# Attention and FFN layer on one core: weight maxima a quarter later, raw weight loads behind a chunk's first tile turn, first x tiles in two loads

**Profile.** How to read it: one execution, slowest core, us unless ns; L and a number is a source line. 1 busy time by engine, 2 the same in 40 slices (tenths; PEclk the granted TensorE clock), 3 DMA queues, 4 the chain that set the end, 5 groups by cost and what they waited for, 6 DMA issues and landing times.

```text
span 2143.6 us, 46393 instructions
## 1 busy us (share of the span) xinstructions
PE 2120.4 (99%) x13016; PEld 1145.5 (53%) x13016; DVE 1764.7 (82%) x4086; ACT 1619.1 (76%) x2346; POOL 1163.6 (54%) x619
## 2 busy tenths in 40 slices
PE   7999999999999999999999999999999999999999
PEld 4455555555555555555555555555555555555555
DVE  7688778878888888888888888888888888888876
ACT  6777777777777777777777777777777777777644
POOL 3555555555555565555556555565555555555400
PEclk9999999999999999999999999999999999999999
DMA  7998888888998888888888888888988889898621
GB/s 177 188 162 159 157 157 158 162 154 158 161 161 158 158 163 156 161 161 162 157 162 161 155 162 160 164 156 156 167 152 160 159 160 158 158 164 157 123 60 39
DMA packets 1201900, 330.09 MB, mean 154 GB/s; under 512 B 1125232, under 2 KB 1201328, under 8 KB 1201840
## 3 DMA queue, kind: packets, MB, share of 16 engines
q1 hardware_dynamic: 1197696, 325.16, 80.2%
q10 hardware_dynamic: 4144, 4.19, 0.6%
HBM read 49.28 MB, written 4.26 MB: 25 GB/s over the span
## 4 chain that ended last, share of the span: by engine, by line
PE 95%; DVE 2%; SPq 1%; DMA 1%; ACT 1%; issue 0%; POOL 0%; DVEq 0%; ACTq 0%; POOLq 0%
PE o_ps L601 30%; PE s_ps L585 30%; PE u_ps L563 15%; PE u_ps L575 8%; PE u_ps L613 4%; PE o_ps L613 4%; PE s_ps L660 3%; PE o_ps L782 1%; PE u_ps L782 1%; SPq L327 0%; DVE stage L1424 0%; DVE mx L1221 0%; ACT prob L815 0%; DMA wo_raw<-w_out 0%; DMA w_raw<-w_qkv 0%
## 5 line engine op out<-in xcount | busy, mean ns | idle before, releaser
L502 POOL TENSOR_TENSOR p_hl<-prob,p_hl 128x1024 f16<-128x1024 f32 x512 | 1090.8, 2131 | 838.2 <-ACT p_hl L824 838.2
L815 ACT ACTIVATE prob<-s_ps,nbias,cst 128x1024 f32<-128x1024 f32 x512 | 616.1, 1203 | 397.2 <-DVE nbias L1223 395.6
L1221 DVE TENSOR_REDUCE mx<-s_ps 128x1 f32<-128x1024 f32 x512 | 625.9, 1222 | 275.9 <-PE s_ps L585 269.6
L601 PE MATMUL o_ps<-pT,v 128*128 128x512 f16 x3072 | 746.2, 379 | 2.9 <-DMA pT<-p_hl 2.9
L585 PE MATMUL s_ps<-kT,qT 128*128 128x512 f16 x3072 | 746.8, 379 | 0.1
L824 ACT CAST p_hl<-prob 128x1024 f16<-128x1024 f32 x512 | 535.1, 1045 | 44.8 <-ACT prob L815 1.3
L601 PEld LDWEIGHTS o_ps<-pT,v 128*128 128x128 f16 x3072 | 300.1, 98 | 366.0 <-issue 4.5
L585 PEld LDWEIGHTS s_ps<-kT,qT 128*128 128x128 f16 x3072 | 295.0, 98 | 306.5 <-issue 0.7
L563 PE MATMUL u_ps<-xnT,w_hl 128*128 (+1 forms) x1518 | 370.3, 380 | 3.1 <-DVE acc L1248 3.1
L563 PEld LDWEIGHTS u_ps<-xnT,w_hl 128*128 128x128 f16 x1518 | 148.5, 98 | 183.1 <-issue 4.6
L575 PEld LDWEIGHTS u_ps<-w_hl,xnT 128*128 (+1 forms) x3048 | 180.8, 98 | 29.7
(11 more groups left out here) (121 smaller groups left out, 1570.5 us busy)
## 6 DMA issues: line engine op xcount, KB each, us to landing
w_raw<-w_qkv SPq DMA_DIRECT2D x132, 192.0 KB, 2.8
pT<-p_hl SPq DMA_TRANSPOSE x1024, 3.2
wo_raw<-w_out SPq DMA_DIRECT2D x64, 128.0 KB, 2.7
stage<-rows SPq DMA_DIRECT2D x64, 128.0 KB, 3.9
out<-acc SPq DMA_DIRECT2D x15, 256.0 KB, 2.1
acc<-x ACTq DMA_DIRECT2D x1, 2944.0 KB, 12.1
rows<-cst SPq DMA_DIRECT2D x64, 1.0 KB, 3.3
xnT<-stage SPq DMA_TRANSPOSE x47, 2.5
```

The lines of the kernel that those rows point to most:

```text
L502: nc.gpsimd.tensor_tensor(p_hl[:, i, LO, :], prob[:, i, :], p_hl[:, i, HI, :], ALU.subtract).then_inc(p_lo, 1)
L601: mm = nc.tensor.matmul(o_ps[c_par][:, :], v[:, par, a, t * P:(t + 1) * P], pT[:, c_par, b, t, :], start=m == 0, stop=m == len(PV) - 1)
L815: nc.scalar.activation(prob[:, i, :], s_ps[i % 2][:, :], ACT.Exp, bias=nbias[:, c:c + 1], scale=col(EXP_SC + head_par), accum_out=rsum[:, ...
L1221: nc.vector.reduce_max(mx[:, c:c + 1], s_ps[i % 2][:, :], X).then_inc(s_max, 1)
```

**Starting point.**

| | us |
|---|---|
| median time | 2146.33 |
| the profiled execution's own time | 2145.78 |
| its span in the profile | 2143.6 |
| TensorE busy, whole span | 2120.4 (99%) |
| TensorE busy of 0 to 14 us | 1.06 |
| TensorE busy of 14 to 25 us | 10.38 |
| TensorE busy of 25 to 45 us | 19.29 |
| TensorE busy of 45 to 60 us | 13.81 |
| TensorE busy of 60 to 75 us | 13.98 |
| TensorE busy of 75 to 95 us | 16.90, granted clock 0.91 |
| TensorE busy of 95 to 1000 us | 905.00, granted clock 1.00 |
| TensorE busy of 1000 to 2000 us | 1000.00, granted clock 1.00 |
| VectorE, ScalarE, GpSimd busy | 1764.7 (82%), 1619.1 (76%), 1163.6 (54%) |

**Reference program.**

```
x = x + attn(layernorm(x), w_qkv, w_out)     # x (4, 1024, 256), 16 heads of 128
x = x + ffn(layernorm(x), w1, w2, w3)        # 704 hidden, weights rounded to -1, 0, 1

qkv    = x @ w_qkv                            # all in float32
logits = einsum('bkpsd,bktd->bkpst', q, k) * 128 ** -0.5
attn   = softmax(logits)
out    = einsum('bkpst,bktd->bkpsd', attn, v) @ w_out
hidden = sigmoid(x @ q(w1).T) * (x @ q(w2).T)
y      = hidden @ q(w3).T
```

**Patch.** Three things move. The first four x tiles are loaded in two pieces, each with its own semaphore, and the four `bn_aggr` come ahead of the first `w_maximum`. On SyncE the raw loads of an even chunk come behind the turns of its tile 0; `values_out` comes between the two turns of tile 3 and `values_in` behind the turns of the next chunk's tile 0; the six `ffn_half` loads come at the end of chunks 0 and 2 of the first body, three each, where they came at the end of chunks 0 and 1. On VectorE `w_maximum` goes from tile step 2 to tile step 3 of an even chunk, behind `v_low`.

```diff
 # SyncE, body
-                    if r % 2 == 0 and not (last and r == 2):
-                        sp.wait_ge(ident_set, 1)
-                        sp.wait_ge(w_split, n + 2)
-                        if not (first and r == 0):
-                            sp.wait_ge(wo_split, n)
-                        raw_load(1 - r // 2, (n + 3) % H)
-                        raw_wo(1 - r // 2, (n + 1) % H)
...
                         turn_high((r + 1) % 2, i)
+                        if i == 3 and maxima:
+                            sp.wait_ge(ident_set, 1)
+                            sp.wait_ge(w_max, n + 2)
+                            if pre and r == 2:
+                                sp.wait_ge(sum_in, 16)
+                            values_out(rows_of(z, 2), both(W_MAX, z), max_out[z])
...
                         turn_low((r + 1) % 2, i)
...
-                        if i == 2 and maxima:
+                        if i == 0 and maxima:
                             sp.wait_ge(ident_set, 1)
-                            sp.wait_ge(w_max, n + 2)
-                            if pre and r == 2:
-                                sp.wait_ge(sum_in, 16)
-                            values_out(rows_of(z, 2), both(W_MAX, z), max_out[z])
-                        if i == 3 and maxima:
+                            sp.wait_ge(w_split, n + 2)
+                            if not (first and r == 0):
+                                sp.wait_ge(wo_split, n)
+                            raw_load(1 - r // 2, (n + 3) % H)
+                            raw_wo(1 - r // 2, (n + 1) % H)
+                        if i == 0 and r % 2 == 1:
                             sp.wait_ge(ident_set, 1)
                             sp.wait_ge(max_out[z], 16 * turn)
                             values_in(rows_of(z, 2), 2, max_in[z])
-                        if first and r < 2 and i == CT - 1:
-                            for j in range(3 * r, 3 * r + 3):
+                        if first and r % 2 == 0 and i == CT - 1:
+                            for j in range(3 * (r // 2), 3 * (r // 2) + 3):
                                 ffn_half(j)
 # ScalarE, start
-            act.dma_start(acc_t[:, 0:CT, :], x_v[:, 0:CT, :]).then_inc(x_in[0], 16)
+            for j in range(2):
+                t = slice(CT // 2 * j, CT // 2 * (j + 1))
+                act.dma_start(acc_t[:, t, :], x_v[:, t, :]).then_inc(x_in[j], 16)
 # VectorE, start
-            dve.wait_ge(x_in[0], 16)
             for c in range(CT):
+                if c % 2 == 0:
+                    dve.wait_ge(x_in[c // 2], 16)
                 last = tile_stats(c, c)
             step(last)
-            w_maximum(0, 16 * KD, wo=False).then_inc(first_max, 1)
             for c in range(CT):
                 nc.vector.bn_aggr(mv[:, c, :], stats[:, c, :])
+            w_maximum(0, 16 * KD, wo=False).then_inc(first_max, 1)
 # VectorE, body
                         if i == 3 and has_v(r, last):
                             dve.wait_ge(v_hi, g + 3)
                             v_low(1 - par, r % 2, bank_a(r))
+                        if i == 3 and r % 2 == 0 and not (last and r == 2):
+                            w_maximum(1 - r // 2, 16 * (KD + (KD + 1) * (it + 1 + r // 2))).then_inc(w_max, 1)
...
-                        if i == 2 and r % 2 == 0 and not (last and r == 2):
-                            w_maximum(1 - r // 2, 16 * (KD + (KD + 1) * (it + 1 + r // 2))).then_inc(w_max, 1)
```

More of the change, by code:

```diff
@@ L158, in layer @@
         u_ps = [pb("u_ps0"), pb("u_ps1")]
-        x_in = [sem("x_in0"), sem("x_in1"), sem("x_in2")]
+        x_in = [sem(f"x_in{j}") for j in range(4)]
         ident_zero, ident_set = sem("ident_zero"), sem("ident_set")
@@ L843, in _ @@
             act.wait_ge(table_set, 1)
-            act.dma_start(acc_t[:, CT:AHEAD, :], x_v[:, CT:AHEAD, :]).then_inc(x_in[1], 16)
-            act.wait_ge(x_in[1], 16)
-            act.dma_start(acc_t[:, AHEAD:TILES, :], x_v[:, AHEAD:TILES, :]).then_inc(x_in[2], 16)
+            act.dma_start(acc_t[:, CT:AHEAD, :], x_v[:, CT:AHEAD, :]).then_inc(x_in[2], 16)
+            act.wait_ge(x_in[2], 16)
+            act.dma_start(acc_t[:, AHEAD:TILES, :], x_v[:, AHEAD:TILES, :]).then_inc(x_in[3], 16)
             act.wait_ge(first_scaled, 1)
@@ L1121, in first_scales @@
                 nc.vector.reciprocal(cst[:, both(W_MUL, par)], cst[:, both(W_INV, par)]).then_inc(first_scaled, 1)
-            dve.wait_ge(x_in[0], 16)
             for c in range(CT):
+                if c % 2 == 0:
+                    dve.wait_ge(x_in[c // 2], 16)
                 last = tile_stats(c, c)
             step(last)
-            w_maximum(0, 16 * KD, wo=False).then_inc(first_max, 1)
             for c in range(CT):
                 nc.vector.bn_aggr(mv[:, c, :], stats[:, c, :])
-            dve.wait_ge(x_in[1], 16)
+            w_maximum(0, 16 * KD, wo=False).then_inc(first_max, 1)
+            dve.wait_ge(x_in[2], 16)
             dve.wait_ge(ident_set, 1)
@@ L1285, in norm_step @@
                         if first:
-                            dve.wait_ge(x_in[2], 16)
+                            dve.wait_ge(x_in[3], 16)
                         else:
```

**Predicted.** TensorE was taken to bound the kernel, with the time decided in the first 95 us. Gains of 6 us against losses of 7 us gave +1 us: 2147.3 us, range 2142.0 to 2151.5.

**After the run.** New time over old: 1.0034, so close to no change.

| | before | changed |
|---|---|---|
| median time, 13 runs each | 2144.85 us | 2151.68 us |
| lowest and highest | 2143.78, 2146.87 | 2147.80, 2158.58 |
| profiled execution, its span | 2145.78, 2143.6 | 2147.80, 2145.9 |

The ratio is 1.0034, 95% interval 1.0026 to 1.0041: 6.8 us slower by the medians. The changed kernel also spreads over 11 us where the one before spreads over 3.

A forecast was written before the change was run, and what follows sets the result against it.

The forecast's parts named there:

- The loop does not change: From 95 to 2000 us TensorE never stands still; changes lie behind slack of a microsecond or so, no difference.
- The old stall goes: At 76.7 us VectorE's wait for raw weights and TensorE's stall behind it vanish: about 4.4 us gained.
- A wait of 1.04 us for turned tiles at 75 us: Near 75 us this 1 us wait goes; with the start's aggregates and earlier third turn, some 1.5 us gained.
- The late broadcast: First body: values issued about 65 us, landing 3.9 us later, hold TensorE's projection until near 72: 4.7 us lost.
- the forecast's own row: Profile row for SyncE's queue in the first body: the second turn ahead of the values leaves at 66.0 us.
- The slower clock behind that stall: Behind TensorE's stall that ends near 72 us, a slower clock costs about 1.3 us.
- In chunks 2 and 3 the same happens smaller: Chunks 2 and 3: late values again, smaller, and ScalarE waits for the fourth FFN piece: 1 to 2 us lost.
- The start gains a few tenths of a microsecond: At the start, aggregates fit ahead of the weights' landing; counted within some 1.5 us gained with two other items.
- the forecast's own sum: Whole kernel: 6 us gained against 7 us lost, +1 us.

The follow-up runs named there:

- all seven other traces: One execution each: changed kernel (two), new order in first body alone, in loop and ending alone, start alone, and changed kernel with either FFN placement; 2144.99 to 2149.77 us.
- the two other traces with this broadcast behind FFN loads: Kernel before with the new order in the first body alone, 2148.92 us; changed kernel with FFN loads back at the end of chunks 0 and 1, 2147.60 us.
- The second traced execution: The changed kernel with the same code, run once more for a trace of another execution: 2149.77 us.
- the second set: The changed kernel run once more, nothing altered: median 2149.65 us, ratio 1.0029 to before.

**Why the change made the kernel slower, and where the prediction missed.**

The changed kernel is 6.8 us slower. What the runs place of that is made in the first four chunks, but for 0.6 to 0.8 us in the last ones. On SyncE's in-order queue the change puts the broadcast of the weight scales behind two more turns and three FFN loads, and issues the last three FFN loads a chunk later. It removes an old stall and makes new ones. In the fastest execution the broadcast went out at 64.66 us instead of 57.76, and TensorE stood 3.64 us for it. Two chunks later ScalarE waited 5.16 us for an FFN piece that is now loaded later, and the next broadcast, behind the last three FFN loads, was late again: 1.79 and 1.41 us of TensorE.

- With the new order in the first body alone the kernel took 2148.71 us where before took 2145.06; with it in the loop and the ending alone 2146.78, which the interval does not tell from before; with the new start alone 2145.14.
- With the whole change, but the FFN loads back at the end of chunks 0 and 1, it took 2146.36 us. On the same chip the changed kernel took 2149.65 and before 2144.17. So the later FFN loads are the largest single part that a run isolates, 3.3 us of 5.5.
- With the first three FFN loads behind the broadcast and the others at the end of chunk 1 it took 2146.40 us, against 2145.06. TensorE still stood 2.88 us for the broadcast. It went out at 61.20, 3.4 us later than before with only the turns to blame, and landed in 4.9 us instead of 3.3 with FFN loads right behind it.

Step by step:

- **The loop does not change: right.** The forecast was that the loop's slack would take up the later maximum and loads. From 127.7 us to 1997.2 us of before all seven other traces take as long as it does, 1869.5 us, within about 0.2 us.
- **The old stall goes: right.** VectorE's 6.25 us for raw weights, TensorE's 3.08 us and the slow stretch behind it were to vanish. They did: the changed kernel gained 4.6 us between the v projections that start at 76.3 and 96.5 us in before (from 2.42 behind to 2.19 ahead). The forecast for this item was 4.4 us. A wait of 1.04 us for turned tiles at 75 us went too, as forecast.
- **The late broadcast: right, with its place and nearly its size.** The forecast had it issued at 65 us, VectorE held until 69 and TensorE at 72, after 4.7 us of standing still. The trace has 64.66, 67.92, 70.95 and 3.64 us; it landed in 3.3 us where 3.9 was forecast. The issue time is in part luck: the forecast's own row had the second turn leave the queue at 66.0, and it gave no reason for 65. The queue ran 1.5 us ahead of that row (the second turn began at 60.73 and not at 62.26).
- **The slower clock behind that stall: sized too small.** It was set at 1.3 us. The fastest execution had no slow stretch, the second one of the same code had 2.5 us, and the two other traces with this broadcast behind FFN loads had 2.8 and 3.0.
- **"In chunks 2 and 3 the same happens smaller", 1 to 2 us: this step failed.** It was 3.9 us in the fastest execution (from 2.19 ahead to 1.75 behind) and 3.0 in the other. With the FFN loads back at the end of chunks 0 and 1 it was zero, and the kernel 3.3 us faster on the same chip. The wait on ScalarE for the fourth FFN piece had been seen and priced too low: the piece landed 5.16 us after ScalarE was ready for it.
- **The start gains a few tenths of a microsecond: not borne out.** The forecast counted the aggregates ahead of the weights' landing as a gain. A second DMA issue on ScalarE's queue moved the table load from 1.23 to 1.76 us and the next x load from 2.74 to 3.28; TensorE's first transposes began at 14.26 to 14.68 in the five traces with the new start, and at 13.80 to 13.89 in the others. The start alone took 2145.14 us against 2145.06, so neither sign can be measured in the time.
- **Left out: the ending.** The new order costs 0.6 to 0.8 us in the last bodies, where TensorE waits 0.47 us for VectorE's low part of the output.

The second traced execution took the median of its set within 0.2 us, so it shows the sum best. Its span is 4.3 us over before's where the forecast was +1: chunks 2 and 3 were 1.5 us worse than the middle of their forecast, the ending 0.8, and the first stall with its slow stretch 0.4 (6.4 against 6.0). Some 0.6 us more is in the forecast's own sum, which took 7 us of losses from items of 7 to 8; with the middle of 1 to 2 us it gives +1.6. The execution of before behind all these differences lay high itself, 1.6 us over the 2144.17 us that before took beside the second set, so that 4.0 us between the two executions' times becomes 5.5 between the medians. The forecast of the time started from this kernel's first three runs, 2146.33 us, where 13 give 2144.85; so it was 4.4 us low, while the forecast of the change was 5.8 us low. The range ended at 2151.5 us, 0.2 under the median of 2151.68, and its chances put 0.74 on a change within 0.2%: it was 0.34%.

The rest stays open. The three parts measured apart add up to 5.45 us, and the second set of runs of the whole change gave 5.5; the first set gave 6.8 with a spread of 11 us. No part alone spreads over more than 3.6 us. What makes the executions above 2152 us is not shown.

**What to carry to other kernels.**

When a small latency-critical DMA moves on an in-order queue, list what now stands ahead of it in the first iteration too, where bulk loads share the queue: what has slack in every later iteration may have none there. Ask the same of each bulk load that moves: who reads it first, and when. A loop whose TensorE is never idle turns every microsecond lost in its first bodies into a microsecond of the end, so trace positions of one recurring matmul group against the kernel before; that places each gain and loss to a tenth of a microsecond. Price a new TensorE stall by its length plus a slow stretch that comes in most executions (1.3 to 3.0 us in seven of the eight traces here), and widen the range to the slow side by it.

**What the runs showed of the hardware.**

After a stall of 3.64 us TensorE went on at full clock in one execution (six matmuls of 512 columns in 1.47 us); after one of 3.90 us in another execution of the same code the first twelve ran at half rate, 0.42 us from start to start, with a granted clock of 0.81 in that 15 us stretch. Between 60 and 110 us the six other traces have one stall of 2.71 to 3.83 us each, and all of them a stretch at half rate behind it. In the kernel with the new start alone it began six matmuls late: they ran at full rate after 2.96 us of standing still, and the next at half. The Trainium skill, "TensorE: Matmul & The Clock Gate", section "Wait — 56ns, not 53.3ns?", gives 426.7 ns from start to start for 512 columns at 1.2 GHz and 215.7 ns at 2.4 GHz. The traces agree within about 1%: 422 to 427 and 216 ns. Shorter stalls of 1.79, 1.41 and 0.85 us were followed by no slow group in any of these traces.

The second turn behind three FFN loads took 3.84 us to leave SyncE's queue where 1.27 is usual, so here bulk loads cost the queue more than their own 1.5 us of issue. With these loads moved behind the broadcast, the long turn moved with them (3.82 us at 64.82). Behind the other three FFN loads it varied: 3.80 us in the fastest execution of the changed kernel, 2.90 in its second trace, and 1.40 in before. The Trainium skill, "DMA: Bandwidth & Descriptors", section "Issuing engines are not separate DMA queues", says that DMAs of all issuing engines end on the same 16 DMA engines and interleave. The DMA share of 0.93 in that stretch is in line with loads and turns sharing them; no run here shows what held the turn.
